# The normalised, transposed input tile made on VectorE from x laid out by columns

**Profiler page.** How to read it: one execution, slowest core, us unless ns; L and a number is a source line. 1 busy time by engine, 2 the same in 40 slices (tenths; PEclk the granted TensorE clock), 3 DMA queues, 4 the chain that set the end, 5 groups by cost and what they waited for, 6 DMA issues and landing times.

```text
span 1733.2 us, 35303 instructions; the slowest of 8 cores (1715.9 to 1733.2 us)
## 1 busy us (share of the span) xinstructions
PE 1617.9 (93%) x10292; PEld 795.5 (46%) x10292; DVE 1105.7 (64%) x2211; ACT 732.5 (42%) x1261; POOL 533.3 (31%) x448
## 2 busy tenths in 40 slices
PE   6999999999999999999999997389999997999996
PEld 2444445444444444444544443144554443544453
DVE  6556788656888755888754888435555553555553
ACT  3236774335774335775334774212222221222221
POOL 0000021100221100221000132356666665665663
PEclk9999999999999999999999999589999998999998
DMA  9994356662556693466423686579999998999998
GB/s 292 203 155 72 122 172 191 148 128 73 185 191 186 138 135 75 155 203 189 118 74 119 212 272 230 194 158 185 181 194 191 190 188 156 184 190 191 183 185 142
DMA packets 98670, 292.49 MB, mean 169 GB/s; under 512 B 12580, under 2 KB 29236, under 8 KB 98496
## 3 DMA queue, kind: packets, MB, share of 16 engines
q0 software_dynamic: 61648, 163.65, 49.5%
q1 hardware_dynamic: 32032, 109.19, 20.7%
q10 hardware_dynamic: 4816, 17.42, 3.4%
HBM read 172.89 MB, written 158.35 MB: 191 GB/s over the span
## 4 chain that ended last, share of the span: by engine, by line
PE 86%; DMA 4%; issue 3%; DVE 3%; ACT 2%; another core or an unknown queue 1%; POOL 0%; DVEq 0%; SPq 0%; ACTq 0%; POOLq 0%
PE pk L446 26%; PE pk L693 24%; PE pk L512 13%; PE pk L470 11%; PE pk L674 4%; DMA rows<-xs,gidx 3%; PE pk L435 2%; PE pk L523 2%; PE pk L482 2%; PE pk L458 1%; DMA stage<-wkvT 1%; ACT xT L1290 1%; PE pk L537 1%; ACT r L1154 1%
## 5 line engine op out<-in xcount | busy, mean ns | idle before, releaser
L693 PE MATMUL pk<-wall,xT 128*128 x2240 | 515.8, 382 | 27.0 <-ACT xT L1290 18.5
L446 PE MATMUL pk<-wkv,lnx 128*128 128x512 bf16 x2048 | 466.8, 381 | 5.6 <-DVE wkv L736 3.0
L1098 DVE SCALAR_TENSOR_TENSOR z<-pk,rows,z 128x512 f32<-128x512 f32 x280 | 210.0, 750 | 260.7 <-PE pk L693 209.6
L316 POOL DMA_INDIRECT xs<-rows,ridx x128 | 133.7, 1044 | 697.0 <-DVE x L806 419.6
L693 PEld LDWEIGHTS pk<-wall,xT 128*128 128x128 bf16 x2240 | 214.1, 98 | 265.6 <-issue 71.5
L1290 ACT COPY xT<-pk 128x1024 bf16<-128x1024 bf16 x140 | 141.7, 1012 | 455.8 <-PE pk L674 297.2
L446 PEld LDWEIGHTS pk<-wkv,lnx 128*128 128x128 bf16 x2048 | 192.8, 98 | 220.8 <-issue 9.1
L380 POOL DMA_INDIRECT out<-z,oidx x140 | 224.7, 1605 | 183.8 <-DVE z L1098 94.3
L1133 ACT ACTIVATE sq<-pk 128x512 f32<-128x512 f32 x256 | 152.3, 595 | 296.2 <-PE pk L446 234.4
L470 PE MATMUL pk<-lnx,wq 128*128 128x512 bf16 x1024 | 241.3, 379 | 0.0
L512 PE MATMUL pk<-mt,q 128*128 128x512 bf16 x1024 | 235.9, 384 | 4.4 <-DVE x L813 2.9
(11 more groups left out here) (119 smaller groups left out, 1368.9 us busy)
## 6 DMA issues: line engine op xcount, KB each, us to landing
x<-x SPq DMA_DIRECT2D x128, 512.0 KB, 5.4
out<-x SPq DMA_DIRECT2D x64, 512.0 KB, 3.9
scr_we<-ew POOLq DMA_DIRECT2D x32, 512.0 KB, 9.3
wall<-scr_we ACTq DMA_DIRECT2D x7, 2048.0 KB
stage<-wkvT SPq DMA_DIRECT2D x8, 1024.0 KB, 15.0
rows<-xs,gidx POOLq DMA_INDIRECT x140
out<-z,oidx POOLq DMA_INDIRECT x140
wq<-wqT POOLq DMA_DIRECT2D x1, 2048.0 KB, 27.1
```

What stands on the lines that cost most here:

```text
L316: eng.indirect_dma_start(xs[k], bass.IndirectOffsetOnAxis(ap=ridx[c % 2][:, 2 * m + k:2 * m + k + 1], axis=0), row[v % NR], None).then_inc ...
L446: inst = eng.matmul(bank, lnx[ch][:, dt * CH + m * 128:dt * CH + (m + 1) * 128], wkv[:, dt * 2 * D + fc * 512:dt * 2 * D + (fc + 1) * 512] ...
L693: inst = eng.matmul(pk[(j % 3) * 2 + oc], xT[j % 2][:, dt * 128:(dt + 1) * 128], wall[:, bass.ds(off + (oc * DT + dt) * 1024, 1024)].bitca ...
L1098: inst = eng.scalar_tensor_tensor(s, pk[(j % 3) * 2 + oc], score(j), s, op0=ALU.mult, op1=ALU.add)
```

**Starting point.**

| | before |
|---|---|
| median of 3 runs | 1733.23 us (1730.16 to 1806.69) |
| profiled execution, time | 1734.77 us |
| its span, slowest core | 1733.2 us (cores: 1715.9 to 1733.2) |
| TensorE matmuls busy | 1617.9 us (93%) |
| VectorE busy | 1105.7 us (64%) |
| ScalarE busy | 732.5 us (42%) |
| chain that ended last | TensorE 86%, transfers 4%, VectorE 3% |
| key and value matmuls (L446) | 466.8 us, 24% of the chain |
| transposes of the first LayerNorm (L435) | 2% of the chain |
| transfers, mean of the span | 169 GB/s |

**Reference program.**

```python
xn = (x - mean(x)) / sqrt(var(x) + 1e-5)           # x: 32 x 2048 x 1024, float32
q, k, v = split(xn @ W_qkv.T)                      # 16 heads of 64
q, k = exp(-0.5 * q**2), exp(-0.5 * k**2)
kv, k_sum = einsum('bhnd,bhne->bhde', k, v), k.sum(axis=2)
out = einsum('bhnd,bhde->bhne', q, kv) / (einsum('bhnd,bhd->bhn', q, k_sum) + 1e-6)
x = x + out @ W_proj.T + b_proj
xn = layernorm(x)
logits = xn @ gate_w.T + gate_b                    # softmax over the best two of eight
x = x + sum_e(score_e * (xn @ expert_w[e] + expert_b[e]))
```

**Change tried.** From the eleventh tile on (`OLD = 10`), TensorE no longer transposes, and `norm1` and `evac1` fall away. A second copy of x comes with the inputs, in which each tile lies with the channels on the partitions (`xc`); it is loaded beside the tile by rows, from which the statistics are still taken. Mean and reciprocal deviation lie one token to a partition; a transfer writes these 8 bytes of each partition to DRAM (`ms_out`), and another reads the row of 1 KB back into every partition (`ms_in`). VectorE subtracts the mean in place in float32 (`center`) and multiplies into `lnx` in bf16 (`scale`). The tile by rows keeps two buffers; the third, and the room of the two `nrm1`, hold the tiles by columns. Statistics and their reciprocal deviation come one tile earlier. The casts of the experts' weights start later: four in the first sequence instead of eleven.

```diff
-WAVE = 5
+WAVE, OLD = 5, 10
...
+    xc_d = dram("xc", [TT * 128, D], F32, "ExternalInput")
...
+    ms_d = dram("ms", [TT, 256], F32, "Internal")
 
     scr_we = [dram(f"scr_we{e}", [4, 128, DT * O // 4], BF16, "Internal") for e in range(E)]
 
...
+    nrm1_at = cur[0]
     nrm1 = [bump(f"nrm1_{i}", [128, D], BF16, 2048) for i in range(2)]
+    xc = [x1[0], at("xc1", [128, D], F32, nrm1_at)]
...
+    ms0 = at("ms0", [128, 256], F32, kt_at)
 
...
+    def x1_slot(u):
+        return u % NX1 if u < OLD else 1 + u % 2
+
+    x1_no = [sum(x1_slot(w) == x1_slot(u) for w in range(u + 1)) for u in range(TT)]
+
+    def ms_of(u):
+        return ms0 if u % NT == 0 else r_s[u % 2][:, 0:256]
+
...
         def load_x1(u):
-            if u >= NX1:
-                eng.wait_ge(v_n1, u - NX1 + 1)
-            eng.dma_start(x1[u % NX1], x_d[u * 128:(u + 1) * 128, :]).then_inc(d_x1[u % NX1], 16)
+            if NX1 <= u < OLD + 2:
+                eng.wait_ge(v_n1, max(w for w in range(u) if x1_slot(w) == x1_slot(u)) + 1)
+            elif u >= OLD:
+                eng.wait_ge(v_s1, u - 1)
+            i = x1_slot(u)
+            eng.dma_start(x1[i], x_d[u * 128:(u + 1) * 128, :]).then_inc(d_x1[i], 16)
+
+        def load_xc(u):
+            if u == OLD:
+                eng.wait_ge(v_n1, OLD)
+            elif u == OLD + 1:
+                eng.wait_ge(p_t1, OLD)
+            else:
+                eng.wait_ge(v_t1, u - 1)
+            eng.dma_start(xc[u % 2], xc_d[u * 128:(u + 1) * 128, :]).then_inc(d_xc[u % 2], 16)
+
+        def ms_out(u):
+            eng.wait_ge(a_r1, u + 1)
+            i = u % 4
+            eng.dma_start(ms_d[u:u + 1, :].rearrange("o (s k) -> (o s) k", k=2),
+                          mv1[:, 2 * i:2 * i + 2]).then_inc(d_ms[i], 16)
+
+        def ms_in(u):
+            b, t = divmod(u, NT)
+            eng.wait_ge(d_ms[u % 4], 16 * ((u - OLD) // 4 + 1))
+            if t == 0:
+                eng.wait_ge(p_out, u - 1)
+            elif b > 0 and t < 3:
+                eng.wait_ge(v_mul, 32 * b)
+            if u >= OLD + 2:
+                eng.wait_ge(v_t1, u - 1)
+            eng.dma_start(ms_of(u), ms_d[u:u + 1, :].partition_broadcast(128)).then_inc(d_mb[u % 2], 16)
 
...
-                if WAVE <= u and u + 4 < TT:
+                if WAVE <= u <= OLD - 3:
                     load_x1(u + 4)
+                if u == OLD - 2:
+                    load_x1(u + 4)
+                    load_xc(OLD)
+                    ms_out(OLD)
+                    ms_out(OLD + 1)
+                    ms_in(OLD)
+                if u > OLD - 2:
+                    if t == 0:
+                        ms_in(u + 1)
+                    if t < NT - 2 and u + 2 < TT:
+                        ms_in(u + 2)
+                    if u + 2 < TT:
+                        load_xc(u + 2)
+                if u >= OLD - 2 and u + 5 < TT:
+                    load_x1(u + 5)
+                if u > OLD - 2 and u + 3 < TT:
+                    ms_out(u + 3)
...
+                    if b + 1 < B and (ch, m) == (0, 0):
+                        ms_in((b + 1) * NT)
...
-                if u >= WAVE and (b == 0 or t > TPC) and casts < 4 * E:
+                if t > (TPC if b > 0 else NT - 5) and casts < 4 * E:
...
-                if t < NT - 1:
+                if u + 1 < OLD:
                     tr1(u + 1)
...
         def stats1(u):
-            eng.wait_ge(d_x1[u % NX1], 16 * (u // NX1 + 1))
-            stats(x1[u % NX1], st1, mv1, u, v_s1)
+            i = x1_slot(u)
+            eng.wait_ge(d_x1[i], 16 * x1_no[u])
+            stats(x1[i], st1, mv1, u, v_s1)
 
...
+        def lnx_of(u):
+            t = u % NT
+            return lnx[t // TPC].rearrange("p (dt s) -> p dt s", dt=DT)[
+                :, :, t % TPC * 128:(t % TPC + 1) * 128]
+
+        def ms_bc(u, k):
+            return ms_of(u).rearrange("p (s k) -> p s k", k=2)[:, :, k].unsqueeze(1).broadcast_to(
+                [128, DT, 128])
+
+        def center(u):
+            eng.wait_ge(d_xc[u % 2], 16 * ((u - OLD) // 2 + 1))
+            eng.wait_ge(d_mb[u % 2], 16 * ((u - OLD) // 2 + 1))
+            c = xc[u % 2].rearrange("p (dt s) -> p dt s", dt=DT)
+            chain(eng.tensor_tensor(c, c, ms_bc(u, 0), op=ALU.subtract))
+
+        def scale(u):
+            if u % NT < 2 and u >= NT:
+                eng.wait_ge(p_q, 32 * (u // NT) - (24 if u % NT == 0 else 0))
+            c = xc[u % 2].rearrange("p (dt s) -> p dt s", dt=DT)
+            eng.tensor_tensor(lnx_of(u), c, ms_bc(u, 1), op=ALU.mult).then_inc(v_t1, 1)
 
...
-                if t < NT - 1:
+                if u + 1 < OLD:
                     evac1(u + 1)
-                if u + 2 < TT:
+                elif t < NT - 1:
+                    center(u + 1)
+                    scale(u + 1)
+                if u + 2 < OLD:
                     norm1(u + 2)
...
-                if u + 3 < TT and t < NT - 1:
+                if u < OLD - 2:
                     stats1(u + 3)
+                if u == OLD - 3:
+                    stats1(u + 4)
+                if u >= OLD - 2 and u + 4 < TT and t < NT - 1:
+                    stats1(u + 4)
...
+                    if b + 1 < B and (ch, m) == (NCH - 2, TPC - 2):
+                        center((b + 1) * NT)
                     if b + 1 < B and (ch, m) == (NCH - 2, TPC - 1):
-                        evac1((b + 1) * NT)
+                        scale((b + 1) * NT)
...
-                if u + 2 < TT:
+                if u + 2 < OLD:
                     rstd1(u + 2)
+                if u == OLD - 2:
+                    rstd1(u + 2)
+                if u >= OLD - 2 and u + 3 < TT:
+                    rstd1(u + 3)
...
+def columns(x):
+    return np.ascontiguousarray(
+        x.reshape(TT, 128, DT, 128).transpose(0, 3, 2, 1)).reshape(TT * 128, D)
+
+
```

More of the change, by code:

```diff
@@ L80, in build @@
     x1 = [bump(f"x1_{i}", [128, D], F32, 4096) for i in range(NX1)]
+    nrm1_at = cur[0]
     nrm1 = [bump(f"nrm1_{i}", [128, D], BF16, 2048) for i in range(2)]
+    xc = [x1[0], at("xc1", [128, D], F32, nrm1_at)]
     lnx = [bump(f"lnx{i}", [128, DT * CH], BF16, WE // 2) for i in range(NCH)]
     wq = bump("wq", [128, DT * D], BF16, WE)
+    kt_at = cur[0]
     kt = [bump(f"kt{i}", [128, D], BF16, 2048) for i in range(2)]
@@ L111, in build @@
     mv1 = bump("mv1", [128, 4 * 2], F32, 32)
-    rs1 = bump("rs1", [128, 4], F32, 16)
     st2 = bump("st2", [128, 4 * 12], F32, 192)
@@ L173, in build @@
     d_x2 = [sem(f"d_x2_{i}") for i in range(NX2)]
+    d_ms, d_mb = [sem(f"d_ms{i}") for i in range(4)], [sem(f"d_mb{i}") for i in range(2)]
+    d_xc = [sem(f"d_xc{i}") for i in range(2)]
     d_st = [sem(f"d_st{i}") for i in range(NX2)]
@@ L228, in build @@
                 order_p(b * NT + ch * TPC + m)
-                if b + 1 < B and (ch, m) == (NCH - 2, TPC - 2):
-                    order7.append(("n1", (b + 1) * NT))
     for m in range(TPC):
@@ L627, in tensor_program @@
                     p_step(v)
-                    if b + 1 < B and (ch, m) == (NCH - 2, TPC - 2):
-                        tr1((b + 1) * NT)
             den(b * 32 + 31)
@@ L730, in norm1 @@
             eng.tensor_scalar(nrm1[u % 2], x1[u % NX1], scalar1=mv1[:, (u % 4) * 2:(u % 4) * 2 + 1],
-                              scalar2=rs1[:, u % 4:u % 4 + 1], op0=ALU.subtract,
+                              scalar2=mv1[:, (u % 4) * 2 + 1:(u % 4) * 2 + 2], op0=ALU.subtract,
                               op1=ALU.mult).then_inc(v_n1, 1)
@@ L993, in vector_program @@
             if b + 1 < B:
-                stats1((b + 1) * NT + 2)
+                stats1((b + 1) * NT + 3)
             for ch in range(NCH - 1):
@@ L1118, in chain, with rstd @@
             eng.wait_ge(a_seq, seq[0])
-        def rstd(mv, rs, t, ready, done):
+        def rstd(mv, r, t, ready, done):
             eng.wait_ge(ready, t + 1)
-            r = rs[:, t % 4:t % 4 + 1]
             chain(eng.activation(r, mv[:, (t % 4) * 2 + 1:(t % 4) * 2 + 2], AF.Ln, bias=eps_s[:, 0:1]))
@@ L1126, in rstd1 @@
         def rstd1(u):
-            rstd(mv1, rs1, u, v_s1, a_r1)
+            rstd(mv1, mv1[:, (u % 4) * 2 + 1:(u % 4) * 2 + 2], u, v_s1, a_r1)
         def gauss(x, dst, done):
@@ L1164, in rstd2 @@
         def rstd2(v):
-            rstd(mv2, rs2, v, v_s2, a_r2)
+            rstd(mv2, rs2[:, v % 4:v % 4 + 1], v, v_s2, a_r2)
         def load_experts(which):
@@ L1220, in scalar_program @@
                 eng.wait_ge(p_kv, 4 * TT)
-                eng.wait_ge(p_t1, TT)
+                eng.wait_ge(v_t1, TT)
                 eng.wait_ge(d_cast, 64 * E)
@@ L1304, in prep_inputs @@
     m["x"] = np.ascontiguousarray(x.reshape(-1, D).astype(np.float32))
+    m["xc"] = columns(m["x"])
     m["wkvT"] = np.ascontiguousarray(W_qkv[D:3 * D, :].T)
```

**Predicted.** The prediction took TensorE to set the time in the key and value stretches: 1733 us, less 33 for dropped transposes, plus 5 for transfers, gives 1705 us, with a range of 1690 to 1735.

**Outcome.** Change in run time: +25.5%.

The change made the kernel slower by a quarter: 2180.8 us (median of 4 runs) against 1734.0 us, ratio 1.255 with a 95% interval of 1.249 to 1.260. That is 447 us, or 8.3 us for each of the 54 changed tiles.

A forecast was written before the change was run, and what follows sets the result against it.

The forecast's parts named there:

- the price of the two hops: Tiles 10 to 63: mean and deviation hops queued behind loads, near their limit; all transfers together take 5 us off the gain.
- the strongest to the other side: Write, read back and loads in one queue outlast a tile; TensorE held 2 us in 54 tiles, about 1808 us; slower 0.10.
- a landing of 8.7 us: Stretch with casts: loads already took 8.7 us; they and the two hops queued behind them get near their limit.
- the queue would be the reason: Rival: write, read back and following loads, issued in order from one queue, last longer than a tile; slower by over 2%: 0.10.
- The gain of 33 us: Key and value stretches, tiles 10 to 63: eight transposes of 0.62 us a tile fall away, all on the path, 33 us.
- VectorE would absorb its 0.8 us a tile: VectorE swaps 1.6 us of work for 2.4 us; 64% busy, so 0.8 us a tile should vanish in idle time.
- The two passes: VectorE's two float32 passes over 1024 elements, priced from the bias addition at 1205 ns: 2.4 us.
- the volume of the column loads would cost little: Another 512 KB a tile: transfers ask 9 us of a 7.7 us tile beside casts, but casts can lag; 5 us in all.

**Why the prediction was wrong.**

The prediction said 1705 us: 33 us gained, since TensorE no longer makes eight transposes in each of 54 tiles, and 5 us lost to transfers. Measured were 2180.8 us.

**The main cause.** The write of mean and deviation put 128 pieces of 8 bytes side by side into 1 KB of DRAM, and SyncE waited for it before it issued the next loads. With that write in and the read back left out the kernel took 2038.7 us; with the same pieces set 512 bytes apart, and nothing else altered, 1753.9 us. Crowded, the write landed after 15.0 us in the median, apart after 6.5 us. Each was ahead of the next tile's loads and of the next write, so a tile of the changed kernel lasted one landing: in the later tiles of a sequence 19.6 us in the median, where it had been 7.8.

**The step that failed: the price of the two hops.** The prediction put them, with all the other transfers, at 5 us in total. They cost some 460 us: without either hop the kernel took 1721.5 us, with both 2180.8. The read back alone brought 1766.2 us (1.011 of the kernel before, against 0.998 without it); the rest is the write and both together. The prediction did name this road as the strongest to the other side, write, read back and loads in order from one queue lasting longer than a tile, but priced it at 2 us a tile. It was 8.5 us. It reckoned with a landing of 8.7 us, read from loads of 512 KB, and had no number at all for a write of 8 bytes a partition; a transfer never seen in the trace was priced as if it were small because its bytes are few.

**That the queue would be the reason** was half of it. With the write issued from ScalarE's own queue, as soon as its values were there, the kernel took 1955.8 us and the write still 14.0 us; the packets of 4096 bytes in SyncE's queue took 251 ns in the mean, and 205 ns without either hop. With the crowded write added to the kernel before and nobody waiting for it, SyncE's queue rose from 20.7% to 25.7% of the span and the time by 0.6%. So crowded writes hold the engines up for other packets too, and cost little where no one waits. The Trainium skill, "DMA: Bandwidth & Descriptors", Back-pressure in remote DMA, says that stalled writes stall the other queues of the engine that sent them; it speaks of writes between cores, and here the casts' packets of 3.4 to 4.9 us right behind a write to the core's own DRAM look alike, but that it is the same mechanism is not shown.

**Packet size.** The Trainium skill, "DMA: Bandwidth & Descriptors", Specifications, gives 512 bytes as the least for full rate, with a read-modify-write below. In these runs the size of the piece did not decide: 128 pieces of 8 bytes each at 512 bytes from the next cost 0.9%, as much as 128 pieces of 512 bytes (0.9%), and the same pieces side by side 17%. Why pieces side by side are slow, whether by such a read-modify-write of the same bytes or otherwise, and up to which distance, was not tried.

**The gain of 33 us was mis-sized.** The prediction took eight transposes a tile at 0.62 us, from busy time. From 590 to 660 us the kernel before made 288 key and value matmuls and the kernel without the hops 304, so a tile went from 7.78 to 7.37 us: 0.41 us, or 22 us for 54 tiles. The busy times of all matmuls there before (keys and values, transposes, outer products) add up to 65.2 + 5.5 + 3.8 = 74.5 us in 70 us; the records overlap, and the sum took the overlap for cost.

**That VectorE would absorb its 0.8 us a tile**, since it was busy for 64% of the span, held in the later tiles of each sequence and failed in the first five, which also carry the last output steps of the sequence before. There VectorE was far from 64%: from 535 to 600 us it was busy for 51.7 of 65 us before and for 55.8 without the hops. From tile to tile it took 10.9 us in the mean in these first tiles before, 11.6 without the hops; in the later ones it fell from 7.8 to 7.4. The two passes took 1.20 and 1.23 us, as forecast (2.4 us together). Without the hops TensorE waited from 420 to 680 us 2.8 us for value copies and 3.0 us for the second normalisation, where before it had waited 2.2 us for a copy of ScalarE. From the start of the third sequence to the copy after its keys and values it took 140.0 us, before 141.0. So without any cost of the hops the change would have been worth 0.2%, which its interval (0.994 to 1.001) does not tell from nothing.

**That the volume of the column loads would cost little** was right: with 28.3 MB more and no hops the transfers were busy throughout from 600 to 660 us (1.04 of the engines' time), the casts landed after 13.6 us in the median in place of 9.3, and TensorE had no gap.

**The clock followed.** The granted clock was 0.74 from 440 to 560 us after the change, between its two levels of 1.2 and 2.4 GHz, where TensorE was busy for 56 of 120 us; it was 1.00 from 340 to 400 and from 600 to 660 us before, where TensorE was busy without a gap. Key and value matmuls took 427 ns instead of 381 in the mean. It followed waits of 349 us, and it can explain little of the loss: these matmuls are 5% of the chain that ended last, some 110 us, and 46 of 427 ns of that would be 12 us, an estimate. With the pieces 512 bytes apart the cores have a mean of 0.97 to 0.98 again.

**Still open.** The changed kernel with both hops and the pieces set apart was not run, so what it would take is not known; the write apart and the read back alone, each by itself, cost 0.9% and 1.1% over the kernel before. How much of the 142 us between the write alone and both hops is the read's own time and how much its packets' place ahead of loads and write; and whether one row read by all partitions is slower to land than 128 rows (124 against 70 ns a packet). Why the cores of the run with the write alone took from 1872 to 2033 us, with median landings of 11.6 us on the fastest and 15.0 on the slowest.

**What to carry to other kernels.**

A small transfer that is awaited inside a loop is priced by its landing and by the pattern it writes, not by its bytes: look for a row of that very pattern, or measure it alone. Do not write many short pieces side by side into one small stretch of DRAM in a loop and then wait for them: 128 pieces of 8 bytes in 1 KB cost 17% here, and 0.9% at 512 bytes from each other. A single packet of 512 bytes from one partition cost nothing that could be measured (0.998). It should also help to keep the wait out of the program that issues the large loads: with nobody waiting, the crowded write cost the kernel before 0.6%; in the changed kernel this was not tried. And take the cost of a group of matmuls from the distance between tiles in the trace, not from its busy time.

**What the runs showed that was not expected.**

- 128 packets of 8 bytes side by side in 1 KB land 4.7 us (the write alone) or 5.6 us (with the read back) after the last of them has started, though each is recorded with 9 or 10 ns; set 512 bytes apart, 0.7 us.
- While they drain, the other queues' packets stall: with the write alone, 192 of the casts' packets of 1024 bytes took over 2 us (up to 5.0), none in the kernel before. The mean packet of 4096 bytes in SyncE's queue took 271 ns with the crowded write, 209 ns with it apart.
- 64 KB written in pieces of 512 bytes (landing 5.8 us) is far cheaper than 1 KB in crowded pieces of 8 (15.0 us).
- Without the hops, the transfers' engines were busy at 1.04 of their time from 600 to 660 us, and TensorE did not wait in that stretch.
